# The result's initial copy: from device memory behind the next weights, or from SBUF ahead of them

### What is the reference?

```python
def cond(x, c, w):                       # x (32, 64, 512), w (200, 64, 64)
    return einsum('bct,bcd->bdt', x, w[c])

def ffn(x):                              # N = 2048 tokens, H = 512, E = 8, I = 352
    gate = softmax(xf @ Wr.T)
    top2_val, top2_idx = top_k(gate, 2)  # at most 640 assignments kept per expert
    comb = zeros(N, E).at[tok, flat_idx].add(where(keep, flat_val, 0))
    g = silu(einsum('nh,eih->eni', xf, Wg))
    u = einsum('nh,eih->eni', xf, Wu)
    y = einsum('ne,enh->nh', comb, einsum('eni,ehi->enh', g * u, Wd))

return x + ffn(cond(x, itok, weights))
```

### What does the change do?

The five transfers that fill `out` read the tiles of x in SBUF, not x in device memory. SyncE issues them once the first two gathers have landed, and the five units of expert 1 follow them (before: the units once the first gather had landed, then the five transfers once all five gathers had). `h4_last` is cleared after the fill has ended, and ScalarE waits for the fill before it first writes `xhi4`, since both lie in the memory of `x_sb`.

```diff
-            sp.wait_ge(xg_in[0], 16)
+            for t in range(2):
+                sp.wait_ge(xg_in[t], 16)
+            out_t = out.rearrange("(j p) h -> p j h", p=P)
+            for q in range(TT // XR):
+                js = slice(q * XR, (q + 1) * XR)
+                sp.dma_start(out_t[:, js, :], x_sb[:, js, :]).then_inc(out_init, 16)
+            sp.dma_start(out_t[:, TT:TT + TPE, :], x_sb[:, 0:TPE, :]).then_inc(out_init, 16)
             for u in range(NU):
                 sp.wait_ge(wlo0_ok, u + 1)
                 load_unit(1, u)
-
-
-            for t in range(TPE):
-                sp.wait_ge(xg_in[t], 16)
-            for q in range(TT // XR):
-                rows = slice(q * XR * P, (q + 1) * XR * P)
-                sp.dma_start(out[rows, :], x[rows, :]).then_inc(out_init, 16)
-            sp.dma_start(out[N:N + CAP, :], x[0:CAP, :]).then_inc(out_init, 16)
...
             for n in range(TPE):
                 gather(n)
-            nc.gpsimd.memset(h4_last[PART:P, :], 0.0).then_inc(rest_clear, 1)
             pool.wait_ge(gates_out, 16)
...
             for n in range(TPE, 2 * TPE):
                 gather(n)
             pool.wait_ge(out_init, 16 * (TT // XR + 1))
+            nc.gpsimd.memset(h4_last[PART:P, :], 0.0).then_inc(rest_clear, 1)
             for n in range(2 * TPE, 3 * TPE - 1):
                 gather(n)
...
                 is_last = s + n == TPE
                 if is_last:
+                    act.wait_ge(out_init, 16 * (TT // XR + 1))
                     base_x_high(1, 0, n)
```

### What did one profiled run look like?

How to read it: one execution, slowest core, us unless ns; L and a number is a source line. 1 busy time by engine, 2 the same in 40 slices (tenths; PEclk the granted TensorE clock), 3 DMA queues, 4 the chain that set the end, 5 groups by cost and what they waited for, 6 DMA issues and landing times.

```text
span 288.1 us, 4153 instructions
## 1 busy us (share of the span) xinstructions
PE 269.5 (94%) x1464; PEld 211.4 (73%) x1464; DVE 136.9 (48%) x289; ACT 137.5 (48%) x242; POOL 169.8 (59%) x156
## 2 busy tenths in 40 slices
PE   7569979979999999999999999999999999999992
PEld 4336343969997888789877887888788788878982
DVE  3235894534344671565135634670674267144241
ACT  2114791335455663664356646654645566354100
POOL 5790006861127877872786278857857883585542
PEclk9959986999999999999999999999999999999999
DMA  6990598999977997896768567976887684364622
GB/s 204 368 306 26 199 364 215 334 363 320 274 261 188 222 207 213 160 191 169 172 86 214 161 189 133 217 209 147 197 171 237 104 174 69 48 81 67 184 91 94
DMA packets 26412, 54.95 MB, mean 191 GB/s; under 512 B 7280, under 2 KB 7408, under 8 KB 26288
## 3 DMA queue, kind: packets, MB, share of 16 engines
q0 software_dynamic: 10656, 22.98, 39.6%
q1 hardware_dynamic: 15728, 31.60, 32.7%
HBM read 39.56 MB, written 20.25 MB: 208 GB/s over the span
## 4 chain that ended last, share of the span: by engine, by line
PE 87%; issue 4%; ACT 2%; DMA 2%; another core or an unknown queue 1%; DVE 1%; POOLq 0%; POOL 0%; SPq 0%; ACTq 0%
PE bank L1255 25%; PE bank L1342 23%; PE bank L1348 11%; PE bank L1229 9%; PE bank L1215 5%; PE bank L1093 3%; PE bank L1355 2%; PE bank L1363 2%; PE bank L1149 2%; PE bank L1105 2%; DMA x_sb<-x 2%; PE bank L1116 1%; PE bank L1283 1%; ACT w L558 1%
## 5 line engine op out<-in xcount | busy, mean ns | idle before, releaser
L460 POOL DMA_INDIRECT xg<-xf_dram,src_row x40 | 39.4, 986 | 71.1 <-PE bank L1215 38.7
L1342 PE MATMUL bank<-xhi,w 128*128 128x512 f32 x280 | 71.4, 397 | 0.0
L504 POOL DMA_INDIRECT out<-y_sb,dst_row x35 | 59.7, 1705 | 14.1 <-issue 10.4
L1255 PE MATMUL bank<-w,hhi 128*128 128x512 f32 (+1 forms) x216 | 67.5, 395 | 0.0
L938 DVE TENSOR_TENSOR w<-raw,w 128x704 fp32r<-128x704 f32 (+1 forms) x35 | 37.4, 1069 | 54.3 <-ACT w L558 43.4
L1342 PEld LDWEIGHTS bank<-xhi,w 128*128 128x128 f32 x280 | 52.5, 188 | 12.6
L472 POOL DMA_INDIRECT gate_g<-gates_dram,src_row x40 | 44.1, 1102 | 12.0 <-issue 11.1
L1255 PEld LDWEIGHTS bank<-w,hhi 128*128 128x128 f32 x216 | 39.1, 188 | 8.0 <-issue 0.3
L1255 PE MATMUL bank<-w,hlo 128*128 128x512 f32 (+1 forms) x108 | 41.8, 387 | 0.0
L1348 PE MATMUL bank<-xlo,w 128*128 128x512 f32 x140 | 38.4, 396 | 0.0
L558 ACT ACTIVATE w<-raw 128x704 fp32r<-128x704 f32 (+1 forms) x40 | 36.7, 922 | 0.0
(11 more groups left out here) (130 smaller groups left out, 290.8 us busy)
## 6 DMA issues: line engine op xcount, KB each, us to landing
raw<-wgu SPq DMA_DIRECT2D x32, 352.0 KB
x_sb<-x SPq DMA_DIRECT2D x8, 512.0 KB, 3.4
raw<-wd SPq DMA_DIRECT2D x8, 512.0 KB
xf_dram<-xf_sb SPq DMA_DIRECT2D x7, 512.0 KB, 3.3
raw<-wd SPq DMA_DIRECT2D x8, 192.0 KB
out<-x SPq DMA_DIRECT2D x1, 1280.0 KB
xg<-xf_dram,src_row POOLq DMA_INDIRECT x40
gate_g<-gates_dram,src_row POOLq DMA_INDIRECT x40
```

The source lines that it names most:

```text
L460: nc.gpsimd.indirect_dma_start(out=xg[:, n % TPE, :], out_offset=None, in_=xf_dram[:, :], in_offset=bass.IndirectOffsetOnAxis(ap=src_row[: ...
L504: nc.gpsimd.indirect_dma_start(out=out[:, :], in_=y_sb[:, n % TPE, :], in_offset=None, out_offset=bass.IndirectOffsetOnAxis(ap=dst_row[:, ...
L1255: last = nc.tensor.matmul(ps[:, cols], left(c), w[:, half, part, o:o + width], start=(c == 0 and q == 0), stop=(closes and c == cs[-1] and ...
L1342: nc.tensor.matmul(ACC_BANK[what][:, :], columns(what, k, part), xhi4[:, k, :], start=(k == 0 and part == 0), stop=False)
```

### What were the times without the change?

| | us |
|---|---|
| median of 3 executions | 288.27 (287.89 to 294.01) |
| the profiled execution: its time / its span | 289.86 / 288.1 |
| TensorE busy in the span | 269.5 (94%) |
| share of the chain that ended last: TensorE / "issue" / DMA | 87% / 4% / 2% |
| expert 0's first product on TensorE starts | 50.89 |
| SyncE issues the five transfers `out<-x` | 58.07 to 61.24 |
| high part of one unit on ScalarE, with its `w_rest` | 0.78 + 0.25 |
| low part of one unit on VectorE, with its `w_rest` | 0.89 + 0.22 |
| `hlo` of one tile on VectorE | 0.56 |
| first scatter into `out` starts | 89.47 |

### What was expected?

The prediction took TensorE to bound the kernel where the change acts, with nothing saved on the path and one 2.0 us wait added: 288.27 + 2.0, or 290.2 us, range 287.0 to 293.2.

### Faster or slower?

Slower: a run takes 3.0% more time than it did.

The kernel took 297.81 us after the change (median of 10, 295.14 to 298.56), against 289.61 us before (10 executions). The ratio is 1.0298 with a 95% interval of 1.0259 to 1.0337: slower by 3%. The ratios here leave disturbed executions out, so they differ a little from quotients of the medians. The profiled execution took 297.2 us, its span is 295.5 us against 288.1 before: 7.4 us more.

The account below looks back on a forecast made before the run.

Parts of the forecast that it names:

- What the change saves: Around the fill of the result: earlier fill and 5.5 MB fewer reads save nothing; at most TensorE's 2.1 us gap goes.
- What it adds: Expert 1's unit 0 queues behind the fill, so tile 1's down product starts near 71.1, not 69.13: 2.0 us later.
- The step that failed first: In the DMA queue up to unit 0: 6.7 MB at 365 GB/s take 18.2 us, so it lands at about 68.6.
- the sum: Whole kernel: 288.27 us plus one 2.0 us delay of tile 1's down product, or 290.2 us.
- The strongest way to a slower kernel: Fill shares engines with small gathers, at 270 GB/s; unit 0 lands near 75 us, time 297; over 2% slower: chance 0.06.

### Why was the prediction wrong?

The prediction was 290.2 us, with a chance of 0.93 that the change stays within 2%, and the range ended at 293.2. Measured: 297.81 us.

The main cause of the outcome is the place of the fill in SyncE's queue. Unit 0 of expert 1's weights (0.36 MB) was issued behind 5.5 MB that nothing needs before some 80 us. ScalarE converts this unit in the middle of expert 0's tile 1, and had to wait for it until 72.35 us in place of 62.80; TensorE stood still from 70.2 to 74.86 us. With the fill put at the new place, but still read from device memory, the kernel took 301.1 us; with only the new source, at the old place, 292.1 us (ratio to before 1.006); with the new fill, but this one unit issued ahead of it, 292.1 us.

Point by point:

- What the change saves. The prediction said that the earlier fill and the reads saved take nothing off the path. Right: 5.5 MB fewer were read from HBM, and no wait in the chain got shorter by it.
- What it adds. The prediction named the mechanism: unit 0 queued behind the fill, ScalarE's wait, the down product of tile 1 as the place where it shows, one wait only. All of it is in the trace. The work between the unit's landing and the down product was put at 2.5 us and measured 2.51 (72.35 to 74.86).
- The step that failed first: "Behind it stand 5.5 MB of fill, 0.8 MB of the other gathers and 0.36 MB of the unit: 6.7 MB". The rate was right (365 GB/s forecast, 364 measured), the amount was not: 7.9 MB had moved when the unit was converted. About half of the excess is GpSimd's: its queue moved 1.4 MB, not 0.8. The list had only expert 0's gathers, and GpSimd issued three of expert 1's, 0.8 MB, between 59 and 64 us, after SyncE had issued the fill and unit 0; they took DMA time ahead of the unit all the same. With these gathers held back until the unit was in, 7.0 MB had moved, 0.7 of them on GpSimd's queue, and the unit came 2.0 us sooner after the fill's start. (Two traces with the same transfers differ by 0.6 us in this time, so 1.4 to 2.0 is what can be said.) The Trainium skill says why that can be (DMA: Bandwidth & Descriptors, section Queues, rings and completion order): each DMA engine goes round between the queues that have work, packet by packet, so a later transfer of another queue doesn't stand behind an earlier one. By that rule, the run with the gathers held back agrees. The other half is SyncE's own: its queue moved 6.5 MB, where fill and unit are 5.9. What else stood in it were the units behind unit 0, so some of their bytes moved before ScalarE had unit 0; why was not tested. In time: the fill started at 50.74 where the prediction had 50.4, and the unit was in at 72.35 and not 68.6, so that the down product came at 74.86 and not 71.1, a delay of 5.7 us where the sum had 2.0.
- The step that was left out: TensorE's clock. The sum took a wait for its length. After 4.7 us without work TensorE got half its clock until about 78.5 us, and the stretch from that down product to expert 1's first product took 21.13 us in place of 19.26: 1.9 us more. With 18 matmuls on constants put into the wait, the clock stayed at 1.00 and the same stretch took 19.27 us; two other kernels with a half clock there took 21.4 and 22.3 us. These are readings of one trace each; the total of the kernel with the extra matmuls (296.7 us, four executions from 295.0 to 299.2) was too scattered to show it. The Trainium skill (TensorE: Matmul & The Clock Gate, section What's actually happening) has 1.2 GHz as the state of an idle array, and the trace agrees.
- The sum as it should have been: 5.7 + 1.9 = 7.6 us at expert 1's first product, against 7.4 us measured at the end of the span.
- The strongest way to a slower kernel was given as 297 us, for a fill that moves at 270 GB/s. The time came out, the reason didn't: the rate was 364. A chance of 0.06 for a loss over 2% was too low: without any cost of the clock, 1.4 MB more in front, 20%, were enough for it, and there were 1.2 MB more.

What stays open: the three variants in which the wait for unit 0 was gone or almost so were still slower than before, by 1.6 to 3 us (ratios 1.006, 1.008 and 1.010; the first interval begins at 1.000). With unit 0 alone ahead of the fill, part of that is the 1.16 us wait for unit 1. In the other two the traces show starts of ScalarE that come 3.7 to 3.9 us late and that no semaphore of a transfer ended: two with the new source at the old place, one with half of the fill behind the units, which also halved TensorE's clock in that execution. Before has one such start too, of 3.66 us. What they are was not tried.

### What carries over to other kernels?

Before a large transfer is moved ahead of others on the same queue, find who needs the next item behind it and when, and count every byte that will be moved until then: the transfer itself, and all that other queues issue in the meantime, since they don't line up behind it. Allow for some of the bytes behind the item as well, here 0.4 to 0.6 MB. A transfer that is needed late (here the fill, at some 80 us) should stand behind one that is needed early (here unit 0, at 62.8 us), however small that one is; 0.36 MB in the right place gave back 5.8 of 8.2 us. And a wait that leaves TensorE idle for some microseconds has to be priced with the slower clock after it, here 1.9 us on top of a delay of 5.7.

### What did the runs show of the hardware?

- The fill of 5.5 MB at the same place moved faster from SBUF than from device memory: up to the conversion of unit 0, 364 GB/s over 21.6 us against 331 GB/s over 24.2 us, with 7.9 and 8.0 MB moved. Measured in one trace each.
- How long SyncE needs to issue depended on what stood in its queue, and not on the bytes alone: the four issues of expert 1's first units took 7.70 us behind the new fill from SBUF, 2.52 us behind the same 5.5 MB from device memory at the same place, and 2.95 us before, with no fill ahead. In the stretch up to unit 0's conversion the queue moved 6.45 MB in 3137 packets with the fill from SBUF, and 6.55 MB in 588 packets with the fill from device memory. That the number of packets is the reason was not tested.
- ScalarE sometimes starts an instruction of expert 0 late though its inputs are there: at 62.44 for a product that TensorE ended at 60.1 in the kernel before, and at 62.16 with the old source at the new place, where TensorE paused 5.31 us before it could go on. The profile calls the releaser "remote". The cause wasn't tested.
- TensorE's clock stayed at 1.00 through pauses of 1.16, 2.10 and 2.33 us. It was 0.50 after one of 4.69 us (after the change), of 5.48 us (gathers held back), of 3.55 and 5.31 us (old source at the new place), and of 3.16 us (half of the fill behind the units).
